# Core product in plain fp32 from one copy of z transposed, with 48 stationary columns

**Profiler page.** The page is one execution under the profiler, slowest core; times in us unless marked ns, Lnnn a source line. Parts: engine busy times, 40 slices in busy tenths (PEclk is TensorE's granted clock), DMA queues, the critical chain, the costliest instruction groups (busy, mean ns, idle before and its releaser), DMA issues.

```text
span 172.3 us, 3809 instructions
## 1 busy us (share of the span) xinstructions
PE 163.7 (95%) x1320; PEld 159.4 (93%) x1320; DVE 104.7 (61%) x301; ACT 62.8 (36%) x199; POOL 20.4 (12%) x55
## 2 busy tenths in 40 slices
PE   6829999999999999999999999999999999999992
PEld 6717799999999999999999999999999999999991
DVE  4746436766666666666666666665656566665673
ACT  3615845533333333333333333333333333333320
POOL 7980000100000000000000000000000000000000
PEclk9985559999999999999999999999999999999999
DMA  2387000463433323333242333333333331111113
GB/s 54 82 215 237 0 0 17 156 215 124 122 122 121 126 95 114 106 116 122 78 152 102 118 111 122 122 122 122 122 122 122 122 122 61 65 61 61 68 56 127
DMA packets 13660, 18.51 MB, mean 107 GB/s; under 512 B 2823, under 2 KB 5539, under 8 KB 13645
## 3 DMA queue, kind: packets, MB, share of 16 engines
q1 hardware_dynamic: 13324, 18.22, 32.2%
q0 software_dynamic: 320, 0.10, 0.4%
HBM read 9.77 MB, written 8.39 MB: 105 GB/s over the span
## 4 chain that ended last, share of the span: by engine, by line
PE 90%; DVE 3%; DMA 2%; SPq 1%; ACT 1%; issue 1%; POOL 0%; DVEq 0%; POOLq 0%
PE pm L433 52%; PE px L418 18%; PE pm L456 4%; PE pz L447 4%; DMA Wb_sb<-in_L_ffn_W_base_dram 2%; PE pz L442 2%; PE pm L469 2%; PE pq L433 1%; PE pq L464 1%; DVE kw_h L782 1%; PE px L464 1%; SPq L278 1%; PE pq L506 1%; PE pm L506 1%; PE pq L418 1%
## 5 line engine op out<-in xcount | busy, mean ns | idle before, releaser
L433 PE MATMUL pm<-WT_h,yT_h 128*128 128x280 f32 (+1 forms) x248 | 76.1, 307 | 0.0
L433 PE MATMUL pm<-WT_l,yT_h 128*128 128x280 f32 (+1 forms) x248 | 70.7, 285 | 0.0
L433 PE MATMUL pm<-WT_h,yT_l 128*128 128x280 f32 (+1 forms) x248 | 70.6, 285 | 0.0
L433 PEld LDWEIGHTS pm<-WT_l,yT_h 128*128 128x128 f32 x248 | 46.9, 189 | 0.0
L433 PEld LDWEIGHTS pm<-WT_h,yT_h 128*128 128x128 f32 x248 | 46.8, 189 | 0.1
L433 PEld LDWEIGHTS pm<-WT_h,yT_l 128*128 128x128 f32 x248 | 46.7, 188 | 0.0
L418 PE MATMUL px<-ablk,x_sb 128*128 (+1 forms) x248 | 35.3, 287 | 0.0
L418 PEld LDWEIGHTS px<-ablk,x_sb 128*128 128x128 f32 x248 | 31.0, 196 | 0.3 <-issue 0.2
L396 POOL CAST tail_s<-bias_rows 3x128 fp32r (+1 forms) x32 | 9.3, 292 | 142.8 <-PE pm L456 124.8
L714 DVE SCALAR_TENSOR_TENSOR small<-wsum_s,aggb_col,pm 128x24 f32<-128x24 f32 x31 | 7.4, 239 | 30.8 <-PE pm L433 30.7
L607 ACT ACTIVATE tail_s<-pz 96x128 fp32r<-96x128 f32 x31 | 8.5, 273 | 46.6 <-PE pz L447 46.6
(11 more groups left out here) (137 smaller groups left out, 158.2 us busy)
## 6 DMA issues: line engine op xcount, KB each, us to landing
x_sb<-in_x_dram SPq DMA_DIRECT2D x32, 256.0 KB, 2.7
out_dram<-out_sb SPq DMA_DIRECT2D x31, 256.0 KB, 2.0
Wb_sb<-in_L_ffn_W_base_dram SPq DMA_DIRECT2D x4, 256.0 KB, 3.6
out_dram<-out_sb SPq DMA_DIRECT2D x2, 128.0 KB, 1.8
W_sb<-in_L_cond_W_dram SPq DMA_DIRECT2D x2, 64.0 KB, 2.1
cond_sb<-in_cond_dram SPq DMA_DIRECT2D x1, 64.0 KB, 1.9
kwS<-kw_h SPq DMA_DIRECT2D x2, 32.0 KB
bias_rows<-aggb_hl SPq DMA_DIRECT2D x3, 16.0 KB, 2.8
```

The source lines that it names most:

```text
L433: last = pe.matmul(pm_of(g, j)[:, half, 0:COLS[half]], s[:, j % YBUFS, k, :], w[:, k, half, 0:COLS[half]], start=(k == 0 and n == 0), stop ...
```

**Timings so far.**

| what | value |
|---|---|
| median of 3 runs | 173.83 us (172.62 to 174.61) |
| profiled execution, span | 172.3 us |
| TensorE matmul busy | 163.7 us (95%) |
| VectorE busy | 104.7 us (61%) |
| ScalarE busy | 62.8 us (36%) |
| GpSimd busy | 20.4 us (12%) |
| chain that ended last, TensorE's share | 90% |
| mean granted TensorE clock | 0.960 |
| wait of TensorE for the low half of z transposed, in all | 0.2 us |

**Computes.**

```python
att = softmax(gelu(gelu(cond @ W0 + b0) @ W1 + b1) @ W2 + b2)        # 128 x 8
y = einsum('boi,bih->boh', einsum('bk,koi->boi', att, weight), x) + (att @ bias_k)[:, :, None]
result = einsum('bsd,od->bso', y, W_base) + b_base                    # 512 -> 512
ax = einsum('bsd,rd->bsr', y, A_w)                                    # 512 -> R = 16
probs = softmax(einsum('bsd,ed->bse', y, router_w))                   # 512 -> E = 8
per_expert = einsum('bsr,erq->bseq', ax, cores)                       # cores: 8 x 16 x 16
mixed = einsum('bseq,bse->bsq', per_expert, probs)
result = result + einsum('bsr,or->bso', mixed, B_w) * 2.0
return x + result
```

**Change tried.** The three fp32r matmuls of the core product become one matmul in plain fp32. Its stationary side is core3, the cores repeated three times side by side (48 columns instead of 96), and its moving side is zT, one fp32 copy of z transposed by ScalarE; VectorE's low half of z transposed, and the high and low halves of the cores, are gone. The result has 48 rows: ScalarE copies all of them to tail_s, and VectorE then turns rows 32 to 47 into the low half. The rows of tail_w are packed likewise: B_w is repeated three times before its transpose (by GpSimd, which also makes core3), one copy by ScalarE fills rows 0 to 47, and VectorE turns rows 0 to 15 into the low half. So rows 0 to 15 carry high x low, rows 16 to 31 high x high, rows 32 to 47 low x high. GpSimd sets tail_s to zero instead of the two core tiles. TensorE waits before the first half of a product for the low half of that tile's y.

```diff
@@ -55,7 +55,7 @@
     assert E * R == P and O % 2 == 0 and D % P == 0 and TILES % GROUP == 0 and BATCH == P
-    HIGH, MIDDLE, LOW, BIAS = 0, 32, 64, 96
+    MIX, MIX_LOW, BIAS = 48, 32, 96
     YBUFS = 4
     NBIAS = 5
@@ -113,7 +113,9 @@
         ar_sb = sb("ar_sb", [SM, D])
         Bw_sb = sb("Bw_sb", [P, O // P, R])
         bb_row = sb("bb_row", [1, O])
+        Bw3_sb = sb("Bw3_sb", [P, O // P, MIX // R, R])
         cores_sb = sb("cores_sb", [P, R])
+        core3 = sb("core3", [P, MIX // R, R])
         WT_h = sb("WT_h", [P, DC, 2, COLS[0]], F32R)
         WT_l = sb("WT_l", [P, DC, 2, COLS[0]], F32R)
         wsum_s = sb("wsum_s", [P, SM])
@@ -124,8 +126,6 @@
         wsum_a = sb("wsum_a", [SM, 1])
         wsum_hl = sb("wsum_hl", [O // P, 2, P], F32R)
         bb_hl = sb("bb_hl", [1, 2, O], F32R)
-        core_h = sb("core_h", [P, BIAS], F32R)
-        core_l = sb("core_l", [P, BIAS], F32R)
         tail_w = sb("tail_w", [P, O], F32R)
         x_sb = sb("x_sb", [P, GROUP, D])
@@ -137,8 +137,7 @@
         esum = sb("esum", [P, 1])
         rinv = sb("rinv", [P, 1])
         z = sb("z", [P, E, R])
-        zT_h = sb("zT_h", [P, P], F32R)
-        zT_l = sb("zT_l", [P, P], F32R)
+        zT = sb("zT", [P, P])
         tail_s = sb("tail_s", [P, 2, P], F32R)
         out_sb = sb("out_sb", [P, GROUP, O])
@@ -151,7 +150,7 @@
         agg_banks = [pq[:], pm[1][:], pm[0][:], pq[:]]
         w_banks = [pm[0][:, 0], pm[0][:, 1], pm[1][:, 0], pm[1][:, 1]]
         arT = pz[:, P:P + DC * SM]
-        bwT = pm[1][0:R, 1]
+        bwT = pm[1][0:MIX, 1]
         wsumT = pm[1][0:O // P, 0, 0:P]
         wsum_bc = pz[:, 0:SM]
@@ -165,7 +164,7 @@
         def pmT(g, j):
-            return (px if last_tile(g, j) else pz)[0:BIAS, P:2 * P]
+            return (px if last_tile(g, j) else pz)[0:MIX, P:2 * P]
         def yT_bank(g, j):
...
@@ -373,12 +372,16 @@
             pool.dma_start(bb_row[:], b_base.unsqueeze(0)).then_inc(ld_bb, 16)
             pool.dma_start(cores_sb[:], cores.rearrange("e r q -> (e r) q")).then_inc(ld_cores, 16)
             pool.wait_ge(ablk_zero_p, 1)
-            pool.memset(core_h[:].bitcast(F32), 0.0)
-            pool.memset(core_l[:].bitcast(F32), 0.0)
+            pool.memset(tail_s[:].bitcast(F32), 0.0)
             pool.memset(tail_w[:].bitcast(F32), 0.0).then_inc(zeros_set, 1)
             pool.wait_ge(zeros_set, 1)
             pool.memset(tail_s[BIAS:P].bitcast(F32), 1.0).then_inc(tail_s_set, 1)
             pool.wait_ge(tail_s_set, 1)
+            pool.wait_ge(ld_bw, 16)
+            pool.tensor_copy(Bw3_sb[:], Bw_sb[:].unsqueeze(2).to_broadcast([P, O // P, MIX // R, R])
+                             ).then_inc(bw3_ok, 1)
+            pool.wait_ge(ld_cores, 16)
+            pool.tensor_copy(core3[:], cores_sb[:].unsqueeze(1).to_broadcast([P, MIX // R, R])).then_inc(core3_ok, 1)
             pool.wait_ge(ld_bb, 16)
             pool.tensor_copy(bb_hl[0:1, 0, :], bb_row[:]).then_inc(bb_h_ok, 1)
@@ -425,6 +428,8 @@
                 par = j % 2
                 if half == 0 and not last_tile(g, j):
                     wait_past(pe, final_ok[par], nth_of_parity(g, j))
+                if half == 0:
+                    wait_past(pe, yT_l_ok, tile_of(g, j))
                 for k in range(k0, k1):
                     if first(g, j) and half == 0:
                         pe.wait_ge(y0_l_ok, k // (DC // 2) + 1)
@@ -442,10 +447,9 @@
                 pe.transpose(pzT(g, j), z[:].rearrange("p e r -> p (e r)"), ident[:]).then_inc(zT_ps, 1)
             def core_product(g, j):
-                pe.wait_ge(zT_l_ok, tile_of(g, j) + 1)
-                for n, (s, w) in enumerate(((core_h, zT_h), (core_h, zT_l), (core_l, zT_h))):
-                    last = pe.matmul(pmT(g, j), s[:], w[:], start=(n == 0), stop=(n == 2))
-                last.then_inc(mT_ps, 1)
+                pe.wait_ge(zT_ok, tile_of(g, j) + 1)
+                pe.matmul(pmT(g, j), core3[:].rearrange("p n c -> p (n c)"), zT[:], start=True, stop=True
+                          ).then_inc(mT_ps, 1)
             def tail(g, j):
@@ -528,9 +532,9 @@
                       start=True, stop=True).then_inc(aggb_ps, 1)
             def transposes_bw():
-                pe.wait_ge(ld_bw, 16)
+                pe.wait_ge(bw3_ok, 1)
                 for c in range(O // P):
-                    last = pe.transpose(bwT[:, c * P:(c + 1) * P], Bw_sb[:, c, :], ident[:])
+                    last = pe.transpose(bwT[:, c * P:(c + 1) * P], Bw3_sb[:, c].rearrange("p n r -> p (n r)"), ident[:])
                 last.then_inc(bwT_ps, 1)
             def column_sums():
@@ -542,12 +546,11 @@
                 r = back(g, j, 1)
                 if first(*r):
                     pe.wait_ge(wsum_l_ok, 1)
-                    pe.wait_ge(yT_l_ok, 1)
                 product(g, j, 0)
                 if first(g, j):
                     transposes_bw()
                 if first(*r):
-                    pe.wait_ge(core_l_ok, 1)
+                    pe.wait_ge(core3_ok, 1)
                 if real(*r):
                     core_product(*r)
                 mix(*ahead(g, j, 2))
@@ -597,14 +600,14 @@
                 act.activation(eprob[:], small[:, R:SM], ACT.Exp, bias=nmax[:, 0:1],
                                accum_out=esum[:, 0:1]).then_inc(eprob_ok, 1)
-            def high_zT(g, j):
+            def copy_zT(g, j):
                 act.wait_ge(zT_ps, tile_of(g, j) + 1)
-                act.activation(zT_h[:], pzT(g, j), ACT.Copy).then_inc(zT_h_ok, 1)
+                act.activation(zT[:], pzT(g, j), ACT.Copy).then_inc(zT_ok, 1)
             def high_mT(g, j):
                 act.wait_ge(mT_ps, tile_of(g, j) + 1)
                 wait_past(act, tail_ps[j % 2], 2 * nth_of_parity(g, j))
-                act.activation(tail_s[0:BIAS, j % 2, :], pmT(g, j), ACT.Copy).then_inc(mT_h_ok, 1)
+                act.activation(tail_s[0:MIX, j % 2, :], pmT(g, j), ACT.Copy).then_inc(mT_h_ok, 1)
             def high_w(k):
                 act.wait_ge(wT_ps, k + 1)
@@ -662,17 +665,12 @@
                 act.wait_ge(bwT_ps, 1)
                 act.wait_ge(zeros_set, 1)
-                for row in (HIGH, MIDDLE):
-                    act.activation(tail_w[row:row + R, :], bwT, ACT.Copy,
-                                   scale=SCALING).then_inc(bwT_h_ok, 1)
-                act.wait_ge(ld_cores, 16)
-                act.activation(core_h[:].rearrange("p (n c) -> p n c", n=3)[:, :, 0:R],
-                               cores_sb[:].unsqueeze(1).to_broadcast([P, 3, R]), ACT.Copy).then_inc(core_h_ok, 1)
+                act.activation(tail_w[0:MIX, :], bwT, ACT.Copy, scale=SCALING).then_inc(bwT_h_ok, 1)
             def step(g, j):
                 r = back(g, j, 1)
                 if real(*r):
-                    high_zT(*r)
+                    copy_zT(*r)
                     high_mT(*r)
                 exps(g, j)
                 if first(g, j):
...
@@ -727,15 +725,11 @@
                                          scalar=rinv[:, 0:1], in1=eprob[:].unsqueeze(2).to_broadcast([P, E, R]),
                                          op0=ALU.mult, op1=ALU.mult).then_inc(z_ok, 1)
-            def low_zT(g, j):
-                dve.wait_ge(zT_h_ok, tile_of(g, j) + 1)
-                low(zT_l[:], pzT(g, j), zT_h[:]).then_inc(zT_l_ok, 1)
-
             def low_mT(g, j):
                 dve.wait_ge(brow_ok, tile_of(g, j) + 1)
                 dve.wait_ge(mT_h_ok, tile_of(g, j) + 1)
-                low(tail_s[MIDDLE:MIDDLE + R, j % 2, :], pmT(g, j)[MIDDLE:MIDDLE + R, :],
-                    tail_s[MIDDLE:MIDDLE + R, j % 2, :]).then_inc(mT_l_ok, 1)
+                low(tail_s[MIX_LOW:MIX, j % 2, :], pmT(g, j)[MIX_LOW:MIX, :],
+                    tail_s[MIX_LOW:MIX, j % 2, :]).then_inc(mT_l_ok, 1)
             def final(g, j):
                 par = j % 2
@@ -838,20 +832,13 @@
             def low_rank_weights():
-                dve.wait_ge(bwT_h_ok, 2)
-                dve.scalar_tensor_tensor(out=tail_w[LOW:LOW + R, :], in0=bwT, scalar=SCALING,
-                                         in1=tail_w[HIGH:HIGH + R, :].bitcast(F32),
+                dve.wait_ge(bwT_h_ok, 1)
+                dve.scalar_tensor_tensor(out=tail_w[0:R, :], in0=bwT[0:R, :], scalar=SCALING,
+                                         in1=tail_w[0:R, :].bitcast(F32),
                                          op0=ALU.mult, op1=ALU.subtract).then_inc(bwT_l_ok, 1)
-                dve.wait_ge(core_h_ok, 1)
-                low(core_l[:, 0:R], cores_sb[:], core_h[:, 0:R])
-                for row in (MIDDLE, LOW):
-                    last = low(core_l[:, row:row + R], cores_sb[:], core_h[:, 0:R])
-                last.then_inc(core_l_ok, 1)
             def step(g, j):
                 r = back(g, j, 1)
-                if real(*r):
-                    low_zT(*r)
                 small_columns(g, j)
                 if real(*r):
                     low_mT(*r)
@@ -866,16 +853,13 @@
                     low_rank_weights()
```

(13 more changed lines are left out.)

**Forecast.** The prediction took TensorE to bound the kernel where the change acts. Per tile 0.22 us removed and 0.22 added gave nothing, and 0.3 us was saved once: 173.8 - 0.3 = 173.5 us, between 172.1 and 174.9 us.

**After the run.** New time over old: 1.044, so slower.

The changed kernel takes 182.0 us (median; 179.13 to 182.87), the kernel before 173.27 us beside it. The ratio is 1.044, with a 95% interval of 1.038 to 1.051: slower by 4.4%. The profiled execution took 181.16 us, with a span of 179.4 us.

The account below looks back on a forecast made before the run.

Parts of the forecast that it names:

- TensorE sets the pace, and what is saved on VectorE is off the path: Steady tiles: TensorE never waits on the core product, so VectorE's dropped low half and the shorter path save nothing there.
- Three fp32r core matmuls cost 0.22 us, one plain fp32 matmul in two instructions costs 0.22 us: Core product in each tile: 0.22 us removed; two instructions at 0.11 us each, read from the mix, added.
- the balance of a tile: Core product on TensorE: removed 0.22 us, added 0.22 us, so nothing in 32 tiles.
- The narrower stationary side doesn't change the product's price, as the 128 moving columns stay: New core product: 48 stationary columns don't shorten its 0.22 us, since the 128 moving columns stay.
- About 0.3 us is saved once, before the first core product: Before the first core product: TensorE's stop from 32.28 to 32.62 us for VectorE's low half goes, about 0.3 us less.
- The end and the added wait cost nothing: Last tail keeps its 0.33 us wait, nothing won; the wait before each product is for something already waited for.
- The strongest way to slower: Front of the fp32 core product: format change costs about 0.08 us per tile, 2.5 us, 176.0 us; slower by over 1%: 0.14.

**Why the prediction was wrong.**

The prediction was 173.5 us, between 172.1 and 174.9, and most likely no change beyond 1%; the kernel takes 182.0 us, slower by 4.4% (3.8 to 5.1%).

The main cause: **a plain fp32 matmul with 48 stationary columns between wide matmuls costs TensorE time at both of its borders: its own weights and those of the matmul behind it are no longer loaded ahead of time.** In each tile the last wide product matmul takes 0.22 us instead of 0.13 from start to start, the core product 0.35 instead of 0.22, and the mix behind it 0.91 instead of 0.87; with 0.02 to 0.03 us more in the product, a tile takes 4.76 us instead of 4.46. Over 31 tiles that is 9 us. What shows it is the change of one number: with 96 stationary columns in the same fp32 product, and all else as changed, the kernel took 173.42 us (ratio to the kernel before 0.996, 0.989 to 1.002), and both gaps were gone.

Point by point:

- *TensorE sets the pace, and what is saved on VectorE is off the path.* Right. VectorE lost 9.6 us of work (104.7 to 95.1) and nothing of it came back in the time.
- *Three fp32r core matmuls cost 0.22 us, one plain fp32 matmul in two instructions costs 0.22 us.* Right for the work where the stationary side is wide, but the balance of a tile was partly luck: at 96 columns the product takes 0.22 us and a tile 4.46 us, as before, while the mix behind it fell from 0.87 to 0.81 us and the rest of the step (large product, tail, transpose) rose from 3.37 to 3.43 us. Neither shift was in the prediction, and they cancel. In the changed kernel a second narrow product placed directly behind the first also adds 0.22 us.
- *The narrower stationary side doesn't change the product's price, as the 128 moving columns stay.* This is the step that failed. The price of the new product, 0.22 us, was read from the mix, which is plain fp32 but with 128 stationary columns; in the changed kernel the product took 0.35 us, the last large-product matmul in front of it 0.09 us more, and the mix behind it 0.04 us more than before (0.91 against 0.87; it is 0.81 where the fp32 product has 96 columns). With 64 columns the kernel took 181.81 us and showed the same gaps, with 80 columns 171.97 us and showed none, so the cost doesn't grow or shrink with the number of columns that are loaded; it is there or not.
- *About 0.3 us is saved once, before the first core product.* Right. The stop of 0.34 us there is gone; in the kernel with 96 columns the first core product starts at 32.35 us, before it started at 32.62, in executions with the same mean clock of 0.960.
- *The end and the added wait cost nothing.* The added wait is in the kernel with 96 columns, which is no slower than before, so it costs nothing that the time shows. At the end nothing was won: with 96 columns the last tail's weight load waited 0.43 us for VectorE's low row, before it waited 0.33.
- *The strongest way to slower: a change of format in front of the core product, 0.08 us per tile, 176.0 us.* The place was right in part, for 0.09 us appeared in front; the reason wasn't, so that the near match in size is luck. With 96 columns the format changes at the same place and costs nothing, and the larger part of the loss lies behind the product, which that rival didn't have.

The trace of the kernel before held a sign of it. Once, near the start, TensorE makes four narrow fp32 transposes of B_w with 16 stationary columns and then the mix, at a granted clock of 1.00, and the mix's weights are loaded after an idle time of 0.23 us for which the profile shows no wait, where the mix of the other tiles has no such gap. It is a weak sign, for one transpose with 4 columns right behind that mix has no gap in front or behind:

```profile
27.38 0.42 PEld L533 LDWEIGHTS pm<-ident,Bw_sb 128*16 128x16 f32 x4
...
28.04 0.97 PEld L418 LDWEIGHTS px<-ablk,x_sb 128*128 128x128 f32 x8 [0.23 <-issue]
```

Width alone isn't the cause either. With the three fp32r matmuls of the kernel before cut to 48 columns, in the same place, there was no gap and the kernel took 171.36 us, 0.991 of before. And the cost is one of borders, not one of each narrow matmul: two narrow fp32 products side by side took 187.98 us, and the second added only its own 0.22 us with no gap; the same two with three wide matmuls between them took 197.65 us, 0.33 us more per tile for one more way in and out. Some 0.08 us of that goes with the return from fp32 to fp32r, which shows behind wide fp32 matmuls too (0.20 us for the first fp32r matmul behind the mix, 0.12 for the next).

The Trainium skill, page TensorEngine Tiling (Array Packing), section Key Properties, says that "Changing tiling mode (not just tile) drains the TensorE", and its section Available Configurations lists 128x64 as a mode beside 128x128. By that rule 48 and 64 columns would be in one mode and 80 and 96 in the other, and the fp32 runs here divide just so. The narrow fp32r matmuls don't fit it unless they run in the wide mode; no run here shows in which mode they run, and why fp32r is spared stays open. That the gaps are a drain of the array is likewise argued and not shown: what the runs show is when the loads start.

**What to carry to other kernels.**

Before making the stationary side of a plain fp32 matmul narrow, look at what stands beside it: here 48 or 64 columns between wide matmuls cost 0.26 to 0.33 us per visit, more than the product's own 0.22 us. Padding with repeated columns to 96 took it all back (173.42 us), and to 80 as well (171.97 us, one execution). If narrow ones can't be widened, put them together: of two side by side, the second had no gap. And take the price of a new matmul from a row with its format and its stationary width, not from one that shares the format alone.

**What the runs showed of the hardware that was not expected.**

- In plain fp32, weight loads weren't started ahead of time at a border between a stationary side of 48 or 64 columns and one of 128: idle times of 0.15 to 0.19 us before the load, in 48 and 64 columns alike; none in 80 and 96.
- In fp32r the same border was free at 48 columns, and the three narrower matmuls took 0.17 us together instead of the 0.22 us at 96, which made the kernel faster by 0.9% (0.3 to 1.4%) with rows 48 to 95 of the core product left out.
- Narrow transposes in plain fp32 had the gap only on the way out: at the start of the changed kernel the load for the 48-column transposes of B_w stands at 25.71 us, the very start of the product matmul before it, but the mix's load behind them comes at 26.36 us after 0.20 us of idle time. The Trainium skill, page TensorEngine Tiling (Array Packing), section Restrictions, says that column tiling disables the transpose mode for fp32 and fp32R input. If narrow transposes therefore run in the wide mode, the missing gap in front fits and the one behind doesn't; no run shows their mode.
